# An attention stage with a hand-placed order, exponentials on the copy, and a mask made by TensorE

## Chip, cores and metric

One core of one Trainium2 chip runs the whole program in a single launch. The metric is the device time of one execution in microseconds (us), smaller being better. The engines are TensorE (PE, with its weight loads as PEld), VectorE (DVE), ScalarE (ACT), GpSimd (POOL) and SyncE (SP), whose queue starts most of the transfers.

## What is computed

Four layers follow each other on 16 batch elements of 256 x 256. The change lies in the third, an attention layer with an additive bias and a mask:

```
q, k, v = heads(x @ Wq + bq), heads(x @ Wk + bk), heads(x @ Wv + bv)   # 16 heads of 16
scores = einsum('bhqd,bhkd->bhqk', q / 4, k) + attention_bias          # 16 x 16 x 256 x 256
scores = where(src_mask, -inf, scores)                                 # the mask depends on the key alone
ctx = softmax(scores) @ v
x = x + (ctx @ Wo + bo)
```

Two layers run before it (conditioning and a routed feed-forward), and a feed-forward with a rotation after it. The mask is the same for all rows of queries of a batch element.

## The kernel before

The stages follow each other, each a block with one instruction stream per engine. In `attention` a batch element is 16 units. A unit is two heads by 128 queries by 256 keys (a 128x512 tile of scores), four units are a burst, four bursts a batch element; `x` counts units, `y` bursts, `b` batch elements. There are 64 bursts. All engines run in program order, and the order is written out by hand: one loop over slots, a slot per unit, in which each engine does its fixed list.

What happens to a unit or a burst, with its lines:

- `scores(y)` (L985, PE): twelve matmuls put the scores of the four units of a burst into PSUM banks 0 to 3. It waits until the bursts before have left these banks (`scored`).
- `add_bias(x)` (L1167, DVE): in two halves, minus (scores plus bias) into the tile `b_prob`, and its row minimum into `b_lowest`. The bias comes from memory, one transfer of 1 MB per burst (L891, SP) that waits for the burst four earlier to be scored. POOL adds the mask to the bias beforehand (L1249, `b_mask_sum`, two instructions per burst).
- `exps(x)` (L1078, ACT): exp(`b_lowest` - `b_prob`) in two halves, in place.
- `turn(x)` (L996, PE): four 128x128 transposes into one of two PSUM banks, so it waits for the copy of the unit two earlier.
- `copy_turned(x)` (L1085 on ACT for even units, L1175 on DVE for odd ones): the turned unit into `b_pT`.
- `apply(y)` (L1013, PE): 32 matmuls with `v`, which also give the row sums; `copy_ctx(y)` (L1093, ACT), `turn_back(y)` (L1023, PE), `sums(y)` and `norm(y)` (L1184, L1191, DVE) finish the burst.

Once per batch element come the turning of x, the projections to q, k and v, the turning of the context and the projection with Wo (L379 to L381 and L937 on PE), each with a copy of the high part on ACT and of the low part on DVE, all through one PSUM bank. POOL spreads the keys into `b_k_apart` (L1237), which waits for `k_low` on DVE (L1135); it adds the bias row `bo` to x (L1242), scales the mask (L1230), masks the four bursts, and after every second batch element splits an eighth of the next stage's weights into high and low parts (L1257, L1259), which I call the weight split.

Of the kernel before, what the change touches and what calls it, by code (L numbers as in the profile page):

```python
# [23 lines left out]
P = 128  # L24
B = 16
# [774 lines left out]

def attention(nc, a, t, ps):
# [9 lines left out]
    with ExitStack() as ctx:  # L811
# [12 lines left out]
        mask8 = [sb(f"b_mask8{l}", [P, TC, S], U8) for l in range(LANES)]  # L824
        mask_sum = [sb(f"b_mask_sum{l}", [P, TC, S]) for l in range(LANES)]
# [18 lines left out]
        score_mm, scored, exped = sem("b_score_mm"), sem("b_scored"), sem("b_exped")  # L844
        turned, applied = sem("b_turned"), sem("b_applied")
        copied = [sem("b_copied_act"), sem("b_copied_dve")]
# [5 lines left out]
        ONCE = 2 * LANES + 1  # L852
# [9 lines left out]
        def in_units(x):  # L862
            return 0 <= x < B * UNITS

        def in_batches(b):
            return 0 <= b < B

        SLOTS = range(-BU, (B + 1) * UNITS)

        def proj(k, when):  # L870

            b = k // UNITS + 1
            return b if k % UNITS == when and 1 <= b < B else None

        def done(k, when):

            b = k // UNITS - 1
            return b if k % UNITS == when and in_batches(b) else None

        def burst_after(k, slots):  # L880

            y = (k - slots) // BU
            return y if (k - slots) % BU == 0 and 0 <= y < B * BURSTS else None
# [3 lines left out]
        @block.sync  # L887
        def _(sp):
            def load_bias(y):
                b, m, c = burst_of(y)  # L890
                sp.dma_start(bias[:, y % BURSTS, :, :], a["fside_Bx16xSxS_0"][b, m * BH:(m + 1) * BH, c * P:(c + 1) * P, :]  # L891
                             .rearrange("h p k -> p h k")).then_inc(bias_in[y % BURSTS], 16)

            def load_mask(b):
                sp.dma_start(mask8[b % LANES][:, :, :], a["mask"][b, 0].rearrange("(c p) k -> p c k", p=P)
                             ).then_inc(mask_in[b % LANES], 16)

            sp.dma_start(head_rows[:, :], a["head_rows"]).then_inc(once_in, 16)
            for b in range(LANES):
                load_mask(b)  # L900
            for y in range(BURSTS):
                load_bias(y)
            sp.dma_start(ff_raw[:, :], a["ff"][:, 0:FP]).then_inc(ff_in, 16)
            for b in range(1, B):
                for y in range(BURSTS * b, BURSTS * (b + 1)):
                    sp.wait_ge(scored, 2 * BU * (y - BURSTS + 1))
                    load_bias(y)
                if b + 1 < B:
                    sp.wait_ge(q["mask"], b)
                    load_mask(b + 1)  # L910
                if b % LANES == 0:
                    sp.wait_ge(ff_lo, b // LANES)
                    sp.dma_start(ff_raw[:, :], a["ff"][:, FP * (b // LANES):FP * (b // LANES + 1)]).then_inc(ff_in, 16)

        @block.tensor
        def _(pe):
# [55 lines left out]
            def scores(y):  # L972
# [7 lines left out]
                if y:  # L980
                    pe.wait_ge(scored, 2 * BU * y)
                for s, (qh, kh) in enumerate(((0, 0), (0, 1), (1, 0))):
                    for e in range(BU):
                        row = e * 2 * HD
                        last = pe.matmul(ps[:, S_BANK + e, :], q_part[l][row:row + 2 * HD, qh, m, c * P:(c + 1) * P],  # L985
                                         k_apart[l][row:row + 2 * HD, m, kh, :, :].rearrange("p j s -> p (j s)"),
                                         start=(s == 0), stop=(s == 2))
                        if s == 2:
                            last.then_inc(score_mm, 1)

            def turn(x):
                pe.wait_ge(exped, 2 * (x + 1))
                if x >= 2:
                    pe.wait_ge(copied[x % 2], x // 2)
# [5 lines left out]
            def apply(y):  # L1000
# [6 lines left out]
                for unit_done in copied:  # L1007
                    pe.wait_ge(unit_done, BU // 2 * (y + 1))
# [20 lines left out]
            for k in SLOTS:  # L1029
                if k % BU == 0 and in_units(k + BU):  # L1030
                    scores(k // BU + 1)
                y = burst_after(k, BU + 1)
                if y is not None:
                    turn_back(y)
                for when, what, which in ((0, turn_x, proj), (2, queries, proj), (4, keys, proj), (6, turn_ctx, done),
                                          (8, output, done), (10, values, proj)):
                    b = which(k, when)
                    if b is not None:
                        what(b)
                if in_units(k + 2):  # L1040
                    turn(k + 2)
                y = burst_after(k, BU - 1)
                if y is not None:
                    apply(y)

        @block.scalar
        def _(act):
# [26 lines left out]
            def exps(x):  # L1074
                r = x % NP_
                for j in range(2):
                    act.wait_ge(scored, 2 * x + 1 + j)
                    act.activation(prob[:, r, j * S:(j + 1) * S], prob[:, r, j * S:(j + 1) * S], ACT.Exp,  # L1078
                                   bias=lowest[:, r, j:j + 1], scale=-1.0).then_inc(exped, 1)
# [17 lines left out]
            for k in SLOTS:  # L1097
                if in_units(k + 1) and (k + 1) % 2 == 0:
                    copy_turned(k + 1)
                y = burst_after(k, BU)  # L1100
                if y is not None:
                    copy_ctx(y)
                if in_units(k + 3):
                    exps(k + 3)
                for when, what, which in ((0, x_high, proj), (2, q_high, proj), (4, k_high, proj), (6, ctx_high, done)):
                    b = which(k, when)
                    if b is not None:
                        what(b)

        @block.vector  # L1110
        def _(dve):
# [43 lines left out]
            def add_bias(x):  # L1155
# [5 lines left out]
                if e == 0:  # L1161
                    dve.wait_ge(bias_in[y % BURSTS], 16 * (b + 1))
                    dve.wait_ge(bias_masked, y + 1)
# [7 lines left out]
            def copy_turned(x):  # L1171
                dve.wait_ge(turned, x + 1)
                if x >= NPT:
                    dve.wait_ge(applied, x // BU - 1)
                dve.tensor_copy(pT[:, x % NPT, :, :].rearrange("p j q -> p (j q)"), ps[:, T_BANK + x % 2, :]  # L1175
                                ).then_inc(copied[x % 2], 1)
# [23 lines left out]
            for k in SLOTS:  # L1200
                y = burst_after(k, BU + 2)
                if y is not None:
                    norm(y)
                if in_units(k + 4) and k % BU:
                    add_bias(k + 4)
                for when, what, which in ((1, x_low, proj), (3, q_low, proj), (5, k_low, proj), (7, ctx_low, done),
                                          (9, residual, done), (11, v_whole, proj)):
                    b = which(k, when)
                    if b is not None:
                        what(b)  # L1210
                if in_units(k + 1) and (k + 1) % 2 == 1:
                    copy_turned(k + 1)
                if in_units(k + 4) and k % BU == 0:
                    add_bias(k + 4)
                y = burst_after(k, BU + 1)
                if y is not None:
                    sums(y)

        @block.gpsimd
        def _(pool):  # L1220
            for l in range(LANES):
                pool.memset(v_tile[l][:, :, :, HD + 1:VT], 0.0).then_inc(once, 1)
                pool.memset(v_tile[l][:, :, :, HD:HD + 1], 1.0).then_inc(once, 1)
            pool.wait_ge(once, ONCE)

            for b in range(B):
                l = b % LANES

                pool.wait_ge(mask_in[l], 16 * (b // LANES + 1))
                pool.tensor_scalar(mask_sum[l][:, :, :], mask8[l][:, :, :], MASKED, 0.0, ALU.mult, ALU.add).then_inc(q["mask"], 1)  # L1230

                pool.wait_ge(q["k_lo"], b + 1)
# [7 lines left out]

                pool.wait_ge(q["x_mm"], b + 1)
                pool.tensor_tensor(t["x3"][:, b, :, :], t["x3"][:, b, :, :],  # L1242
                                   rows[:, ROWS["bo"]:ROWS["bo"] + 1, :].to_broadcast([P, TC, D]), ALU.add).then_inc(q["x3b"], 1)
                pool.wait_ge(q["mask"], b + 1)
                for y in range(BURSTS):
                    pool.wait_ge(bias_in[y], 16 * (b + 1))
                    for half in range(2):
                        part = bias[:, y, half * BU:(half + 1) * BU, :]
                        last = pool.tensor_tensor(part, part, mask_sum[l][:, y % TC:y % TC + 1, :]  # L1249
                                                  .to_broadcast([P, BU, S]), ALU.add)  # L1250
                    last.then_inc(bias_masked, 1)

                if b % LANES == LANES - 1:
                    i = b // LANES
                    pool.wait_ge(ff_in, 16 * i + 16)
                    eighth = slice(FP * i, FP * (i + 1))
                    pool.tensor_copy(t["ff"][:, 0, eighth], ff_raw[:, :]).then_inc(ff_hi, 1)  # L1257
                    pool.wait_ge(ff_hi, i + 1)
                    pool.tensor_tensor(t["ff"][:, 1, eighth], ff_raw[:, :], t["ff"][:, 0, eighth].bitcast(F32),  # L1259
                                       ALU.subtract).then_inc(ff_lo, 1)  # L1260
# [267 lines left out]
```

## Time and profile before

| | |
|---|---|
| median of 3 runs | 939.41 us (938.58 to 940.37) |
| the profiled execution | 936.65 us, of which 934.9 us are the span of its instructions |
| granted TensorE clock, mean over the span | 0.952 |
| attention, from its first scores to the end of its last residual add | 278 to 727 us |
| stage before / feed-forward after | 0 to 267 us / 727 to 935 us |

A profile has one line per instruction on each engine. An engine that stands idle before an instruction is shown with what released it. Busy time of PE is modelled and contains the time in which the last matmul drains.

### The profile page before, as it was taken

The page shows a single profiled execution, that of the slowest core. Times are in us where ns is not written, and L with a number is a line of the kernel's source. Part 1 is how long each engine was busy: PE and PEld are TensorE (multiplying, and loading weights), DVE is VectorE, ACT ScalarE, POOL GpSimd, SP SyncE. Part 2 cuts the span into 40 slices and gives each one's busy share as a digit, 9 for nine tenths or more (in the row PEclk, how much of TensorE's full clock was granted, in tenths as well). Part 3 has the DMA queues.
Part 4 walks back from the last instruction along what each step waited for, and adds up shares of the span by engine and source line. Part 5 has one row for each costly group of instructions (what it writes and reads, how often), then busy time and mean ns, then how long its engine had stood idle before and what let it go on. Part 6 is the DMA issues. An engine that isn't in the chain of part 4 may idle for free. (4 is left out here: it accounts for less than half of the span.)

```text
span 934.9 us, 21688 instructions
## 1 busy us (share of the span) xinstructions
PE 778.9 (83%) x7349; PEld 672.2 (72%) x7350; DVE 659.2 (71%) x2217; ACT 583.5 (62%) x1250; POOL 630.1 (67%) x527
## 2 busy tenths in 40 slices
PE   3669878779736888898888888888887799999996
PEld 2658667667535777777677777767765699999996
DVE  4367998998736788878788887878886545555542
ACT  2036555556316877777877777787775656666662
POOL 1134655666549998989899898889981255666653
PEclk9589989899977999999999999999999799999998
DMA  8610111010053555455555544555540000000000
GB/s 275 199 33 18 43 46 37 31 25 24 13 161 126 184 158 177 151 157 163 156 179 158 176 151 153 168 152 183 154 132 2 1 23 22 22 22 22 22 20 26
DMA packets 90001, 92.75 MB, mean 99 GB/s; under 512 B 7532, under 2 KB 85268, under 8 KB 89780
## 3 DMA queue, kind: packets, MB, share of 16 engines
q1 hardware_dynamic: 87860, 87.36, 29.9%
q10 hardware_dynamic: 1728, 3.15, 1.1%
q8 instruction: 53, 0.87, 0.4%
q0 software_dynamic: 320, 1.05, 0.3%
q14 instruction: 40, 0.33, 0.1%
HBM read 87.32 MB, written 4.23 MB: 98 GB/s over the span
## 5 line engine op out<-in xcount | busy, mean ns | idle before, releaser
L1249 POOL TENSOR_TENSOR b_bias<-b_bias,b_mask_sum 128x1024 f32<-128x1024 f32 x128 | 300.1, 2385 | 0.0
L1167 DVE CUSTOM_DVE_ANT_0 b_prob<-ps,b_bias 128x256 f32<-128x256 f32 x512 | 190.3, 419 | 62.4 <-PE ps L985 54.0
L1078 ACT ACTIVATE b_prob<-b_prob,b_lowest 128x256 f32<-128x256 f32 x512 | 224.5, 505 | 8.9 <-DVE b_lowest L1167 8.9
L996 PE MATMUL ps<-ident,b_prob 128*128 128x128 f32 x1024 | 153.0, 277 | 46.3 <-ACT b_prob L1078 23.5
L996 PEld LDWEIGHTS ps<-ident,b_prob 128*128 128x128 f32 x1024 | 115.3, 141 | 65.9 <-ACT b_prob L1078 57.4
L1085 ACT ACTIVATE b_pT<-ps 128x512 f32<-128x512 f32 x128 | 76.6, 598 | 36.1 <-PE ps L996 36.1
L1175 DVE COPY b_pT<-ps 128x512 f32<-128x512 f32 x128 | 87.6, 684 | 3.5 <-PE ps L996 1.3
L1237 POOL TENSOR_SCALAR b_k_apart<-b_k,b_of_pair 128x512 fp32r<-128x512 f32 x64 | 43.1, 692 | 47.3 <-DVE b_k L1135 47.3
L379 PE MATMUL ps<-c_h_part,w_ff 128*128 128x256 f32 x256 | 73.9, 289 | 0.8 <-DVE c_h_part L1404 0.8
L381 PE MATMUL ps<-c_h_part,w_ff 128*128 128x256 f32 x256 | 73.1, 286 | 0.0
L380 PE MATMUL ps<-c_h_part,w_ff 128*128 128x256 f32 x256 | 73.1, 286 | 0.0
L379 PE MATMUL ps<-w_ff,c_act_part 128*128 128x256 f32 x256 | 73.0, 285 | 0.0
L381 PE MATMUL ps<-w_ff,c_act_part 128*128 128x256 f32 x256 | 72.5, 283 | 0.0
L380 PE MATMUL ps<-w_ff,c_act_part 128*128 128x256 f32 x256 | 72.4, 283 | 0.0
L1013 PE MATMUL ps<-b_pT,b_v 128*32 128x128 f32 x2048 | 69.2, 276 | 0.9 <-DVE b_pT L1175 0.9
L1414 DVE TENSOR_TENSOR c_act_part<-c_act,c_act_part 128x512 fp32r<-128x512 f32 x64 | 47.3, 740 | 30.0 <-ACT c_act_part L1375 28.7
L985 PE MATMUL ps<-b_k_apart,b_q 32*128 32x512 f32 x768 | 62.8, 428 | 2.0 <-POOL b_k_apart L1237 2.0
L1013 PEld LDWEIGHTS ps<-b_pT,b_v 128*32 128x32 f32 x2048 | 52.0, 109 | 11.6 <-issue 11.6
L578 ACT ACTIVATE a_f<-a_v,shift,scale 128x256 f32<-128x256 f32 x64 | 34.9, 593 | 38.6 <-DVE a_v L701 38.4
L1444 POOL TENSOR_TENSOR x<-x,rows 128x512 f32 (+1 forms) x16 | 23.6, 1473 | 51.9 <-DVE c_norm L1397 51.9
L1358 ACT ACTIVATE c_h<-ps,vecs 128x256 f32<-128x256 f32 x32 | 16.3, 561 | 66.6 <-PE ps L1327 66.6
L759 POOL TENSOR_TENSOR a_st<-a_st,halves 128x1 f32<-128x1 f32 x32 | 24.5, 767 | 44.5 <-DVE a_st L692 44.5
(200 smaller groups left out, 2113.5 us busy)
## 6 DMA issues: line engine op xcount, KB each, us to landing
b_bias<-in_fside_Bx16xSxS SPq DMA_DIRECT2D x64, 1024.0 KB, 5.5
x_lane<-in_x SPq DMA_DIRECT2D x16, 256.0 KB, 2.7
out<-c_rot SPq DMA_DIRECT2D x16, 256.0 KB, 2.1
a_ada<-ada_scratch ACTq DMA_DIRECT2D x12, 256.0 KB, 3.2
b_ff_raw<-in_ff SPq DMA_DIRECT2D x8, 256.0 KB, 5.4
rows<-in_rows SPq DMA_DIRECT2D x1, 1152.0 KB, 12.6
p_w<-in_L_cond_W SPq DMA_DIRECT2D x1, 1024.0 KB, 9.4
w_sr_w<-in_sr_w SPq DMA_DIRECT2D x2, 512.0 KB, 7.7
```

What stands on the lines that cost most here:

```text
L379: pe.matmul(out, lhs[0], rhs[0], start=first, stop=False)
L380: pe.matmul(out, lhs[0], rhs[1], start=False, stop=False)
L381: return pe.matmul(out, lhs[1], rhs[0], start=False, stop=last)
L985: last = pe.matmul(ps[:, S_BANK + e, :], q_part[l][row:row + 2 * HD, qh, m, c * P:(c + 1) * P], k_apart[l][row:row + 2 * HD, m, kh, :, :]. ...
L996: last = pe.transpose(ps[:, T_BANK + x % 2, j * P:(j + 1) * P], prob[:, x % NP_, j * P:(j + 1) * P], t["ident"][:, :])
L1013: last = pe.matmul(ps[h * VT:(h + 1) * VT, V_BANK, g * P:(g + 1) * P], v_tile[b % LANES][:, kc, m * BH + head, :], pT[:, (BU * y + head // ...
L1078: act.activation(prob[:, r, j * S:(j + 1) * S], prob[:, r, j * S:(j + 1) * S], ACT.Exp, bias=lowest[:, r, j:j + 1], scale=-1.0).then_inc(e ...
L1085: act.activation(pT[:, x % NPT, :, :].rearrange("p j q -> p (j q)"), ps[:, T_BANK + x % 2, :], ACT.Copy).then_inc(copied[x % 2], 1)
L1167: dve.tensor_tensor_reduce(prob[:, r, j * S:(j + 1) * S], ps[:, S_BANK + e, j * S:(j + 1) * S], bias[:, y % BURSTS, 2 * e + j, :], -1.0, 3 ...
L1175: dve.tensor_copy(pT[:, x % NPT, :, :].rearrange("p j q -> p (j q)"), ps[:, T_BANK + x % 2, :]).then_inc(copied[x % 2], 1)
L1249: last = pool.tensor_tensor(part, part, mask_sum[l][:, y % TC:y % TC + 1, :] .to_broadcast([P, BU, S]), ALU.add)
L1414: dve.tensor_tensor(a_part[l][:, 1, 2 * j:2 * j + 2, :], act_[l][:, 2 * j:2 * j + 2, :], a_part[l][:, 0, 2 * j:2 * j + 2, :].bitcast(F32), ...
```

## The change

Only `attention` changes. The work of a unit keeps its shape, with these edits:

1. **Order.** The loop over slots is replaced by one over ticks, eight to a unit. Every kind of step has its own place in ticks, for units one per position in the burst. On each engine the steps run in the order of these places. `turn` of a burst's last two units now comes after the next burst's `scores`, `apply` of a burst two bursts behind `scores`, and the even units are copied by DVE, the odd ones by ACT. On POOL masks, keys and the weight split become separate steps.
2. **One unit of four (position 1)** has no `exps`. POOL takes the difference `b_lowest - b_prob` (`less_lowest`, two instructions of 128x256), the difference is turned, and ACT takes the exponential in the copy of the turned unit out of PSUM.
3. **One burst of four (the first of each batch element)** is not masked by POOL. TensorE adds the mask: four matmuls of a scaled identity with the mask row, in bf16, open the accumulation of its four score banks. POOL copies the mask to bf16 for it.
4. Counters are split by position, and the loads for the weight split move to odd batch elements.

```diff
+TICK = 8
+UNIT_AT = {
+    "bias": (-23, -31, -32, -35),
+    "exps": (-30, -67, -25, -26),
+    "less": (54, -32, 16, -22),
+    "turn": (-7, -8, -9, -2),
+    "copy": (-9, -10, -4, -14),
+}
+BURST_AT = {
+    "scores": -29, "apply": 54, "ctx_copy": 54, "ctx_back": 67, "sums": 60, "norm": 67, "mask": -87
+}
+BATCH_AT = {
+    "x_mm": -155, "x_hi": -160, "x_lo": -137, "q_mm": -113, "q_hi": -121, "q_lo": -101, "k_mm": -87,
+    "k_hi": -89, "k_lo": -78, "v_mm": -30, "v_in": -41, "keys": -59, "mask_bits": -58, "bo": -58,
+    "c_mm": 192, "c_hi": 187, "c_lo": 191, "o_mm": 208, "x4": 206, "ff": 51,
+}
...
+        def on_act(x):
+
+            return x % BU not in (0, 2)
+
+        def late(x):
+
+            return x % BU in (1,)
+
+        def product_mask(y):
+
+            return y % BURSTS in (0,)
...
-                if b % LANES == 0:
+                if b % LANES and b // LANES:
                     sp.wait_ge(ff_lo, b // LANES)
...
+                if product_mask(y):
+                    pe.wait_ge(q["mask"], b + 1)
+                    for e in range(BU):
+                        pe.matmul(ps[:, S_BANK + e, :], masked[:, :],
+                                  mask[l][:, :].rearrange("p (o s) -> p o s", o=1).to_broadcast([P, 2, S]),
+                                  start=True, stop=False)
...
             def turn(x):
-                pe.wait_ge(exped, 2 * (x + 1))
+                pe.wait_ge(exped[x % BU], 2 * (x // BU + 1))
...
                 act.activation(pT[:, x % NPT, :, :].rearrange("p j q -> p (j q)"), ps[:, T_BANK + x % 2, :],
-                               ACT.Copy).then_inc(copied[x % 2], 1)
+                               ACT.Exp if late(x) else ACT.Copy).then_inc(copied[x % BU], 1)
...
+            def less_lowest(x):
+
+                r = x % NP_
+                for j in range(2):
+                    part = prob[:, r, j * S:(j + 1) * S]
+                    pool.wait_ge(scored, 2 * x + 1 + j)
+                    pool.tensor_scalar(part, part, -1.0, lowest[:, r, j:j + 1], ALU.mult, ALU.add).then_inc(exped[x % BU], 1)
...
+            for k in TICKS:
+                for b in batches(k, "bo"):
+                    residual_bias(b)
+                for b in batches(k, "ff"):
+                    if b % LANES == LANES - 1:
+                        split_ff(b // LANES)
+                for b in batches(k, "keys"):
+                    keys_apart(b)
+                for y in bursts(k, "mask"):
+                    if not product_mask(y):
+                        mask_bias(y)
+                for b in batches(k, "mask_bits"):
+                    mask_bits(b)
+                for x in units(k, "less"):
+                    if late(x):
+                        less_lowest(x)
```

With these places the steady order around burst y is, on PE: `turn` of units 0 and 1 of y-1, `turn_back(y-3)`, `scores(y)`, `turn` of units 2 and 3 of y-1, `apply(y-2)`, and so on. On DVE: the biases of units 0 and 1, a copy, the biases of units 2 and 3, a copy, `sums` and `norm`. On POOL: `less_lowest` of unit 1 of y, then the mask of y+2. In the third burst of a batch element POOL has instead, after `less_lowest`: every second time the weight split, then keys, `bo` and the two mask instructions for the next batch element. The projections stand between these steps on PE, one or two a burst.

## Rows read from the trace of the kernel before

**Rows 1.** Windows: span, busy (count) of PE, PEld, DVE, ACT, POOL, clock, DMA.
```profile
462.99:490.25 27.26, 23.75 (x304) 19.56 (x304) 22.16 (x89) 21.18 (x51) 25.12 (x16) 1.00 0.51 159
490.25:517.49 27.24, 23.73 (x304) 19.52 (x304) 22.17 (x89) 21.17 (x51) 23.30 (x14) 1.00 0.54 168
```
**Rows 2.** Timeline of PE: scores of bursts 0, 4, 60 and 63 (start, us, engine).
```profile
278.07 0.97 PE L985 MATMUL ps<-b_k_apart,b_q 32*128 32x512 f32 x12 [1.98 <-POOL b_k_apart L1237]
...
309.85 0.97 PE L985 MATMUL ps<-b_k_apart,b_q 32*128 32x512 f32 x12
...
691.63 0.97 PE L985 MATMUL ps<-b_k_apart,b_q 32*128 32x512 f32 x12
...
709.43 0.98 PE L985 MATMUL ps<-b_k_apart,b_q 32*128 32x512 f32 x12
```
**Rows 3.** Timeline of one burst without projections; brackets: idle before, and releaser.
```profile
473.33 0.97 PE L985 MATMUL ps<-b_k_apart,b_q 32*128 32x512 f32 x12
...
474.23 0.66 PE L996 MATMUL ps<-ident,b_prob 128*128 128x128 f32 x4
474.32 0.42 DVE L1167 CUSTOM_DVE_ANT_0 b_prob<-ps,b_bias 128x256 f32<-128x256 f32 x1 [0.92 <-PE ps L985]
...
475.02 0.42 DVE L1167 CUSTOM_DVE_ANT_0 b_prob<-ps,b_bias 128x256 f32<-128x256 f32 x1
...
475.42 1.70 ACT L1078 ACTIVATE b_prob<-b_prob,b_lowest 128x256 f32<-128x256 f32 x4
...
476.37 0.65 PE L996 MATMUL ps<-ident,b_prob 128*128 128x128 f32 x4 [0.83 <-ACT b_prob L1078]
...
476.83 0.69 DVE L1175 COPY b_pT<-ps 128x512 f32<-128x512 f32 x1
477.06 0.60 ACT L1085 ACTIVATE b_pT<-ps 128x512 f32<-128x512 f32 x1
...
477.67 0.63 PE L996 MATMUL ps<-ident,b_prob 128*128 128x128 f32 x4 [0.64 <-DVE b_pT L1175]
...
478.22 1.08 PE L1013 MATMUL ps<-b_pT,b_v 128*32 128x128 f32 x32
...
479.23 0.97 PE L985 MATMUL ps<-b_k_apart,b_q 32*128 32x512 f32 x12
```
**Rows 4.** Timeline of PE: first matmul of a projection; the weight loads after it.
```profile
455.10 0.39 PE L379 MATMUL ps<-b_x,w_Wq 128*128 128x256 f32 x1 [0.47 <-DVE b_x L1114]
...
456.49 0.89 PEld L996 LDWEIGHTS ps<-ident,b_prob 128*128 128x128 f32 x8
```
**Rows 5.** Timeline of POOL over one batch element.
```profile
462.99 2.69 POOL L1237 TENSOR_SCALAR b_k_apart<-b_k,b_of_pair 128x512 fp32r<-128x512 f32 x4 [3.87 <-DVE b_k L1135]
465.65 1.28 POOL L1242 TENSOR_TENSOR x<-x,rows 128x512 f32<-128x512 f32 x1
466.89 18.75 POOL L1249 TENSOR_TENSOR b_bias<-b_bias,b_mask_sum 128x1024 f32<-128x1024 f32 x8
485.58 0.62 POOL L1257 CAST w_ff<-b_ff_raw 128x512 fp32r<-128x512 f32 x1
486.28 1.30 POOL L1259 TENSOR_TENSOR w_ff<-b_ff_raw,w_ff 128x512 fp32r<-128x512 f32 x1
487.67 0.62 POOL L1230 TENSOR_SCALAR b_mask_sum<-b_mask 128x512 f32<-128x512 uint8 x1
```
**Rows 6.** Groups by line on POOL, whole span: busy us, mean ns, idle before.
```profile
L791 POOL TENSOR_SCALAR a_z<-a_z,a_rs 128x256 f32<-128x256 f32 x32 | 14.9, 478 | 1.3 <-POOL a_rs L759 1.1
```
**Rows 7.** Transfers: issues, KB each, median us from issue to landing.
```profile
b_bias<-in_fside_Bx16xSxS SPq DMA_DIRECT2D x64, 1024.0 KB, 5.5
```
**Rows 8.** Timeline, start of the stage: POOL's first masks, DVE's first bias.
```profile
280.45 18.65 POOL L1249 TENSOR_TENSOR b_bias<-b_bias,b_mask_sum 128x1024 f32<-128x1024 f32 x8
285.27 0.42 DVE L1167 CUSTOM_DVE_ANT_0 b_prob<-ps,b_bias 128x256 f32<-128x256 f32 x1 [8.20 <-POOL b_bias L1249]
```
**Rows 9.** Timeline, end of the stage: the last residual add.
```profile
726.18 0.69 DVE L1153 TENSOR_TENSOR x<-ps,x 128x512 f32<-128x512 f32 x1 [2.27 <-PE ps L381]
```

More of the change, by code:

```diff
@@ L860, in bank_of, with masked_by_pool, units, bursts @@
             return X_BANK if b else at_first
[L862 to L883, printed above, removed]
+        def on_act(x):
[4 more added lines that the diff above has]
+            return y % BURSTS in (0,)
+        def masked_by_pool(y):
+            b, r = divmod(y, BURSTS)
+            return b * 3 + sum(not product_mask(e) for e in range(r + 1))
+        def units(k, what):
+            for e in range(BU):
+                x, rest = divmod(k - UNIT_AT[what][e], TICK)
+                if rest == 0 and x % BU == e and 0 <= x < B * UNITS:
+                    yield x
+        def bursts(k, what):
+            y, rest = divmod(k - BURST_AT[what], TICK * BU)
+            return range(y, y + 1) if rest == 0 and 0 <= y < B * BURSTS else ()
+        def batches(k, what, first=0):
+            b, rest = divmod(k - BATCH_AT[what], TICK * UNITS)
+            return range(b, b + 1) if rest == 0 and first <= b < B else ()
+        TICKS = range(-2 * TICK * UNITS, TICK * UNITS * (B + 2))
         block = ctx.enter_context(nc.Block())
@@ L1028, in _ @@
             pe.wait_ge(once, ONCE)
[L1029 to L1033, printed above, removed]
-                    turn_back(y)
[L1035 to L1044, printed above, removed]
+            for k in TICKS:
+                for x in units(k, "turn"):
+                    turn(x)
+                for y in bursts(k, "apply"):
+                    apply(y)
+                for y in bursts(k, "ctx_back"):
+                    turn_back(y)
+                for y in bursts(k, "scores"):
+                    scores(y)
+                for b in batches(k, "c_mm"):
+                    turn_ctx(b)
+                for b in batches(k, "k_mm", first=1):
+                    keys(b)
+                for b in batches(k, "o_mm"):
+                    output(b)
+                for b in batches(k, "q_mm", first=1):
+                    queries(b)
+                for b in batches(k, "v_mm", first=1):
+                    values(b)
+                for b in batches(k, "x_mm", first=1):
+                    turn_x(b)
         @block.scalar
@@ L1096, in _ @@
                 what(0)
[L1097 to L1101, printed above, removed]
-                    copy_ctx(y)
[L1103 to L1108, printed above, removed]
+            for k in TICKS:
+                for x in units(k, "copy"):
+                    if on_act(x):
+                        copy_turned(x)
+                for x in units(k, "exps"):
+                    if not late(x):
+                        exps(x)
+                for b in batches(k, "c_hi"):
+                    ctx_high(b)
+                for y in bursts(k, "ctx_copy"):
+                    copy_ctx(y)
+                for b in batches(k, "k_hi", first=1):
+                    k_high(b)
+                for b in batches(k, "q_hi", first=1):
+                    q_high(b)
+                for b in batches(k, "x_hi", first=1):
+                    x_high(b)
         @block.vector
@@ L1199, in _ @@
                 what(0)
-            for k in SLOTS:
-                y = burst_after(k, BU + 2)
-                if y is not None:
-                    norm(y)
[L1204 to L1216, printed above, removed]
+            for k in TICKS:
+                for x in units(k, "copy"):
+                    if not on_act(x):
+                        copy_turned(x)
+                for x in units(k, "bias"):
+                    add_bias(x)
+                for b in batches(k, "c_lo"):
+                    ctx_low(b)
+                for b in batches(k, "k_lo", first=1):
+                    k_low(b)
+                for y in bursts(k, "norm"):
+                    norm(y)
+                for b in batches(k, "q_lo", first=1):
+                    q_low(b)
+                for b in batches(k, "x4"):
+                    residual(b)
+                for y in bursts(k, "sums"):
                     sums(y)
+                for b in batches(k, "v_in", first=1):
+                    v_whole(b)
+                for b in batches(k, "x_lo", first=1):
+                    x_low(b)
         @block.gpsimd
@@ L1243, in _, with mask_bias @@
                                    rows[:, ROWS["bo"]:ROWS["bo"] + 1, :].to_broadcast([P, TC, D]), ALU.add).then_inc(q["x3b"], 1)
+            def mask_bias(y):
+                b, _m, c = burst_of(y)
                 pool.wait_ge(q["mask"], b + 1)
[L1245 to L1251, printed above, removed]
@@ new lines, in mask_bias, with split_ff @@
+                for half in range(2):
+                    part = bias[:, y % BURSTS, half * BU:(half + 1) * BU, :]
+                    last = pool.tensor_tensor(part, part, mask_sum[b % LANES][:, c:c + 1, :].to_broadcast([P, BU, S]), ALU.add)
+                last.then_inc(bias_masked, 1)
+            def split_ff(i):
+                pool.wait_ge(ff_in, 16 * i + 16)
+                eighth = slice(FP * i, FP * (i + 1))
+                pool.tensor_copy(t["ff"][:, 0, eighth], ff_raw[:, :]).then_inc(ff_hi, 1)
+                pool.wait_ge(ff_hi, i + 1)
+                pool.tensor_tensor(t["ff"][:, 1, eighth], ff_raw[:, :], t["ff"][:, 0, eighth].bitcast(F32),
+                                   ALU.subtract).then_inc(ff_lo, 1)
```

42 lines of the change are left out of this document (24 added, 18 removed).

## Prediction

> **What bounds the kernel now.** I read the windows first. Over two batch elements in mid-stage [rows 1] no engine is full: of 27.25 us PE is busy 23.7, DVE 22.2, ACT 21.2, POOL 23.3 or, with the weight split, 25.1. The clock is granted in full. So neither an engine nor the clock sets the pace, but the order in which the engines wait for each other. The scores of bursts 4 and 60 [rows 2] give the period over 14 batch elements: (691.63 - 309.85) / 14 = 27.27 us.
>
> The timeline of a burst without projections [rows 3] shows the waits. From scores to scores it takes 479.23 - 473.33 = 5.90 us. PE stands idle for 0.83 us until ACT has the exponentials of the next unit, and for 0.64 us until DVE has copied a bank. DVE in turn stands for 0.92 us until the scores come, since these are issued behind `apply`, and `apply` behind the transposes. It is a circle: scores, bias, exponential, transpose, copy, apply, scores. POOL isn't in it: it idles 3.87 us ahead of the keys [rows 5] until DVE has them, and a mask is always ready.
>
> **What each engine has to do per batch element afterwards.**
>
> PE. I take distances between starts, which hold no drain. Scores to the next transposes take 474.23 - 473.33 = 0.90; apply to scores 479.23 - 478.22 = 1.01, and the hop into apply 0.10 [rows 3]; eight transposes take 0.89, so a turned unit 0.45; a projection takes 456.49 - 455.10 = 1.39 [rows 4]. For `turn_back` I count half a unit, 0.22, and for the turning of x or of the context one unit. Sum: 4 x (0.90 + 4 x 0.45 + 0.22 + 1.11) + 4 x 1.39 + 2 x 0.45 = 22.6 us. The mask adds four matmuls of 512 columns. No bf16 matmul is in the trace. The nearest is the projection: twelve matmuls of 256 columns in 1.39, or 0.23 for 512 columns, hence 0.93. Below it lies half of that (0.46), above it the pace of the fp32 transposes, 0.11 for 128 columns, hence 1.8. I take 0.93: PE needs 23.5 us.
>
> DVE keeps all its instructions: 22.2 us.
>
> ACT loses eight exponentials of 256 columns, which follow each other at 1.70 / 4 = 0.42 [rows 3], so 21.2 - 3.4 = 17.8. The four copies that now take an exponential cost between a plain copy, 0.60, and two exponentials, 0.85; I take 0.60. Even the upper end adds 1.0 to an engine with 9 us to spare, so this edit costs nothing as long as PE or POOL is later.
>
> POOL loses one burst of masks, 18.75 / 4 = 4.69. It gains a copy of the mask of 256 columns; I take 0.5, between nothing and the 0.62 of the 512-column one [rows 5]. And it gains eight differences of 128x256. The nearest row is an instruction with the same form (one tile, one scalar per partition, two operations), 0.478 [rows 6]. Below lies half an instruction of the keys, 2.66 / 4 / 2 = 0.33; above, the two-tile add of 128x512, 1.24 [rows 5]. I take 0.48, so 0.96 a unit and 3.8 in all. POOL then needs 23.3 - 4.7 + 3.8 + 0.5 = 22.9 us, and 24.7 with the weight split.
>
> So the floor falls from a circle of 27.27 to 23.5 us (PE) and 24.7 us (POOL, every second time).
>
> **What the new order leaves of the waits.** I walk it with the distances above, t = 0 at the scores of a burst.
>
> A plain burst: DVE has the first scores at 0.99 and needs 0.69 a unit (474.32, 475.02), with one copy between: the last unit is scored at about 4.5, and the next scores can start. DVE meanwhile has a copy, `sums` and `norm`, about 1.1 us, which cover the 0.99 until these scores arrive. That is where the 0.92 us of DVE go. PE works through transposes of the older burst, apply and `turn_back` in these 4.5 us. Unit 0 is turned when its exponentials are there, at about 4, after apply rather than before it. So the two waits of PE go too, and such a burst could take 4.6 us on PE and DVE.
>
> It can't on POOL. POOL takes `less_lowest` of this burst and then a mask, 0.96 + 4.69 = 5.65 us, and is in order. The next `less_lowest` waits behind the mask, the transposes of that unit wait for it, and behind them on PE stand `turn_back` and the next scores, for which DVE waits. Bursts with projections need 5.4 to 6 us on PE anyway, so POOL and PE stay nearly level there.
>
> The tight place is the third burst, where POOL waits for the low part of the keys. By DVE's queue, every item counted as 0.69 and `sums` with `norm` as 0.5: the first scores with the mask come at 0.93 + 0.99 = 1.9; four units, two copies, one low part and `sums` with `norm` bring it to the second burst at 7.2, the same again to the third at 12.6, and three units, a copy and the low part of the keys to 16.0. On POOL follow keys 2.66, `bo` 1.24, mask 1.1, `less_lowest` 0.96: at 22.0. Then PE turns the unit (0.45), projects v (1.39), turns back (0.22) and starts the next scores, at 24.1. With the weight split POOL isn't back in time: its first difference is done at about 4.0 (two units after 1.9, and 0.7 behind them), two masks with two differences take it to 15.3, the split (487.67 - 485.58 = 2.1) to 17.4. The next scores start at 25.5. The mean is 24.8.
>
> How good is such a walk? For the plain burst of before it gives apply at 4.81 and the next scores at 5.82, where the rows have 4.89 and 5.90. I add 1 to 1.5%, and take **25.1 us** per batch element.
>
> Waits that are new and should cost nothing: the scores with the mask wait for POOL's copy of it, which stands in POOL's queue ahead of a difference that PE has waited for already. On SP the load for the weight split waits for a split finished a batch element earlier. A bias transfer is issued when the burst four earlier is scored and lands 5.5 us later [rows 7]; POOL wants it some 10 us after the issue. If that cover of 4 us went, POOL's mask and then `less_lowest` would be late by the rest.
>
> **Start and end.** Now the first bias add waits for POOL's first two mask instructions, at 285.27 [rows 8]. Afterwards the first burst has none, but `less_lowest` of it stands behind the mask of the second, so little is gained at once: by the walk 2 to 3 us up to burst 4. I take 2.4. From burst 60 to 63 it is 17.8 us now [rows 2] and 16.4 by the walk: 1.4 gained. At the end the last two applies now come behind the last transposes, with `norm` of the first between them: from the last scores to the last residual add 18.1 instead of 726.87 - 709.43 = 17.4 [rows 2, 9], 0.7 lost.
>
> **Sum.** 14 x (27.27 - 25.1) = 30.4; 30.4 + 2.4 + 1.4 - 0.7 = 33.5 us less. The profiled execution took 936.65 us, 2.8 below the median of the runs shown. It would take 903.2, and a median run 906.
>
> **The rivals.**
>
> *A. POOL sets the pace.* If a difference costs more than the row of its form, say the 0.67 of a 512-column one, POOL needs 8 x 0.19 = 1.5 us more, and every `less_lowest` is late. The period is then some 26.2 us, the gain 14 x 1.07 + 2.7 = 18, the time 922. For it: POOL has the least room, and each difference waits twice for DVE. Against it: the row has just this form.
>
> *B. Slower.* If a difference costs what two tiles of 512 columns cost, 1.24, POOL needs 8 x 0.76 = 6 us more. With the weight split every second time that is a mean of 23.8 + 6 = 29.8, a period 2.5 above today's: 15 x 2.5 = 38 us, the time 977. It decides from about 0.9 us a difference: there 23.8 + 3.4 makes today's 27.27. For it: POOL is the engine that gets the work, ahead of which nothing else of its kind stands in this stage. Against it: the one-tile rows are at 0.48 and 0.67.
>
> The Trainium skill, in "GPSIMD Engine Reference", section "Engine selection", speaks against giving GpSimd elementwise work, as it is about twice as slow with two inputs and about line rate with one. An estimate by that page, twice the 0.42 of ACT, puts a difference at 0.84, close to where B decides, and the period at about 27, the time at 935. The row of the one-input form, 0.478, agrees with the second half of that rule and not with the first.
>
> *C. Nothing comes of it.* The waits for ACT and DVE go, but the wait for `less_lowest` behind a mask of 4.7 us takes their place in each burst, and the period stays at 27.2: 939. That needs POOL to lose 3 us a batch element to hops. The POOL rows show instructions end to end, which speaks against it.
>
> *D. PE alone.* If the split costs nothing and the mask 0.46, the period comes down to 24.1: 14 us less than forecast, 892.
>
> **How the numbers follow.** Forecast 0.60 (897 to 914), A 0.24 (914 to 930), B 0.07, C 0.04, D 0.05. The likeliest case gives the time, 906. From 896 to 927 lie all of the forecast and most of A, some 0.82. A change under 0.2%, about 1.9 us, can't be told from none: faster 0.60 + 0.24 + 0.05 = 0.89, less a little of A; same 0.04; slower 0.08.
>
> **What would show it.** Right: a window of one batch element about 25 us long with PE over 0.93 busy; the mask matmuls about 0.23 apart; a difference about 0.48; PE's wait ahead of `turn` for ACT and DVE nearly gone, and what is left of it named after POOL's difference, longest in the third burst and above all with the weight split; DVE's wait for scores below 0.3 us a burst. Wrong: differences above 0.6, masks slower than 4.69 a burst, PE waiting for POOL in each burst, or POOL waiting for a bias transfer.

## The result and the profile after

The median went from 939.89 us (938.58 to 941.62, 4 runs) to 906.03 us (905.33 to 906.79, 4 runs): a ratio of 0.9639, interval 0.9621 to 0.9657. The profiled execution took 906.06 us with a span of 904.3, against 936.65 and 934.9 before.

The windows of two batch elements after, from mask matmul to mask matmul, the first with the weight split (columns as in [rows 1]):
```profile
461.04:486.60 25.56, 24.29 (x311) 19.79 (x308) 21.78 (x89) 18.41 (x42) 24.62 (x24) 1.00 0.64 196
486.60:510.91 24.31, 24.27 (x310) 19.77 (x308) 21.77 (x89) 18.41 (x42) 22.73 (x22) 1.00 0.51 160
```
Before, no engine was full [rows 1]. Now PE is busy for 24.27 of 24.31 us without the split. With it the same work takes 1.25 us longer, and POOL has 24.62 of 25.56.

The timeline of PE after (start, us, engine, group; brackets: idle before, and releaser): a burst with the mask, then the end of the batch element:
```profile
461.04 1.03 PE L1019 MATMUL ps<-b_mask,b_masked 128*128 128x512 bf16 x4
462.00 0.97 PE L1025 MATMUL ps<-b_k_apart,b_q 32*128 32x512 f32 x12
462.90 0.66 PE L971 MATMUL ps<-ident,x 128*128 128x128 f32 x4
463.40 1.04 PE L1036 MATMUL ps<-ident,b_prob 128*128 128x128 f32 x8
464.36 1.08 PE L1053 MATMUL ps<-b_pT,b_v 128*32 128x128 f32 x32
465.38 1.09 PE L1036 MATMUL ps<-ident,b_prob 128*128 128x128 f32 x8
466.31 0.38 PE L1063 MATMUL ps<-ident,b_ctxT 128*128 128x128 f32 x2
466.62 0.97 PE L1025 MATMUL ps<-b_k_apart,b_q 32*128 32x512 f32 x12
...
484.46 0.66 PE L1036 MATMUL ps<-ident,b_prob 128*128 128x128 f32 x4 [1.27 <-POOL b_prob L1288]
```
The waits for ACT and DVE that the plain burst had [rows 3] are gone here. The one wait left comes once in two batch elements, for POOL's difference, and its 1.27 us are the gap between the two windows. POOL's timeline says what that difference stood behind [rows 5]:
```profile
475.47 0.95 POOL L1288 TENSOR_SCALAR b_prob<-b_prob,b_lowest 128x256 f32<-128x256 f32 x2
476.36 0.62 POOL L1326 CAST w_ff<-b_ff_raw 128x512 fp32r<-128x512 f32 x1
477.06 1.29 POOL L1328 TENSOR_TENSOR w_ff<-b_ff_raw,w_ff 128x512 fp32r<-128x512 f32 x1
478.33 2.74 POOL L1305 TENSOR_SCALAR b_k_apart<-b_k,b_of_pair 128x512 fp32r<-128x512 f32 x4
481.01 1.30 POOL L1311 TENSOR_TENSOR x<-x,rows 128x512 f32<-128x512 f32 x1
482.24 0.42 POOL L1295 CAST b_mask<-b_mask 128x256 bf16<-128x256 uint8 x1
482.73 0.62 POOL L1296 TENSOR_SCALAR b_mask_sum<-b_mask 128x512 f32<-128x512 uint8 x1
483.46 0.95 POOL L1288 TENSOR_SCALAR b_prob<-b_prob,b_lowest 128x256 f32<-128x256 f32 x2
```
Split, keys, `bo` and mask follow each other without a gap, 7.0 us between two differences.

The starts of scores that answer to [rows 2] are 284.13, 312.42, 661.47 and 677.13, for bursts 0, 4, 60 and 63. So the period is (661.47 - 312.42) / 14 = 24.93 us, against 27.27. By places, profile against profile: up to burst 4's scores 2.6 us lost; 14 x (27.27 - 24.93) = 32.7 gained; from burst 60 to 63 15.66 instead of 17.80, 2.1 gained; from there to the end of the last residual add 18.6 instead of 17.4, 1.2 lost. That makes 31.0; the feed-forward behind takes 0.5 longer, and 30.6 lie between the two profiled executions. Of the 2.6 lost at the start 0.5 lie ahead of the stage: its first projection starts at 269.90 instead of 269.36, and in the profiles below anywhere from 269.2 to 272.4, though no edit touches what comes before.

### The profile page after: what moved, and what is told of

Read it like the earlier page. It is cut to its first block and busy times, and to the rows that moved or that the text cites. A ratio compares the mean times of both kernels' runs of the same rounds, so it can differ in the third digit from the quotient of the medians.

```text
span 904.3 us, 21912 instructions
## 1 busy us (share of the span) xinstructions
PE 792.0 (88%) x7413; PEld 678.7 (75%) x7414; DVE 653.7 (72%) x2217; ACT 539.5 (60%) x1122; POOL 622.4 (69%) x640
## 5 line engine op out<-in xcount | busy, mean ns | idle before, releaser
L1320 POOL TENSOR_TENSOR b_bias<-b_bias,b_mask_sum 128x1024 f32<-128x1024 f32 x96 | 226.9, 2385 | 0.1
L1218 DVE CUSTOM_DVE_ANT_0 b_prob<-ps,b_bias 128x256 f32<-128x256 f32 x512 | 186.9, 420 | 23.5 <-PE ps L1025 22.6
L1123 ACT ACTIVATE b_prob<-b_prob,b_lowest 128x256 f32<-128x256 f32 x384 | 173.1, 501 | 16.6 <-DVE b_lowest L1218 16.3
L1036 PEld LDWEIGHTS ps<-ident,b_prob 128*128 128x128 f32 x1024 | 111.9, 141 | 53.1 <-issue 32.4
L1288 POOL TENSOR_SCALAR b_prob<-b_prob,b_lowest 128x256 f32<-128x256 f32 x128 | 60.6, 484 | 16.1 <-DVE b_lowest L1218 14.4
L1500 DVE TENSOR_TENSOR c_act_part<-c_act,c_act_part 128x512 fp32r<-128x512 f32 x64 | 47.3, 740 | 30.4 <-ACT c_act_part L1461 29.3
```

Of the source, the lines that this page charges most:

```text
L1036: last = pe.transpose(ps[:, T_BANK + x % 2, j * P:(j + 1) * P], prob[:, x % NP_, j * P:(j + 1) * P], t["ident"][:, :])
L1218: dve.tensor_tensor_reduce(prob[:, r, j * S:(j + 1) * S], ps[:, S_BANK + e, j * S:(j + 1) * S], bias[:, y % BURSTS, 2 * e + j, :], -1.0, 3 ...
L1288: pool.tensor_scalar(part, part, -1.0, lowest[:, r, j:j + 1], ALU.mult, ALU.add).then_inc(exped[x % BU], 1)
L1320: last = pool.tensor_tensor(part, part, mask_sum[b % LANES][:, c:c + 1, :].to_broadcast([P, BU, S]), ALU.add)
```

## Experiments

| kernel | median (lowest to highest), us | ratio to before (interval) | period, bursts 4 to 60 |
|---|---|---|---|
| the whole change | 906.03 (905.33 to 906.79) | 0.9639 (0.9621 to 0.9657) | 24.93 |
| order alone | 901.35 (900.11 to 903.48) | 0.9592 (0.9572 to 0.9613) | 24.87 |
| the parts in the old order | 954.26 (952.89 to 954.88) | 1.0159 (1.0139 to 1.0179) | 28.27 |
| order and mask, no differences | 912.52 (910.05 to 914.25) | 0.9703 (0.9676 to 0.9730) | 25.46 |
| order and differences, no mask on PE | 980.72 (975.68 to 983.11) | 1.0411 (1.0377 to 1.0445) | 29.84 |
| whole, start mended | 902.90 (902.11 to 903.80) | 0.9602 (0.9583 to 0.9621) | 24.93 |
| order alone, same start edit | 902.43 (899.98 to 903.95) | 0.9596 (0.9573 to 0.9620) | 24.88 |
| whole, start, `bo` moved | 892.14 (891.21 to 894.39) | 0.9497 (0.9472 to 0.9522) | 24.25 |
| the same, split moved too | 895.63 (895.14 to 895.67) | 0.9527 (0.9507 to 0.9548) | 24.56 |
| whole, mask twice | 918.85 (915.90 to 920.55) | 0.9765 (0.9738 to 0.9793) | 25.79 |
| whole, differences twice | 966.75 (966.49 to 967.76) | 1.0285 (1.0263 to 1.0306) | 28.97 |

**Order alone.** ACT takes all exponentials, with a place of my own for those of position 1, and POOL masks all bursts, the first of a batch element at a place of my own too; its copy of the mask to bf16 falls away (not shown).
```diff
-    "exps": (-30, -67, -25, -26),
+    "exps": (-30, -19, -25, -26),
...
-            return x % BU in (1,)
+            return False
...
-            return y % BURSTS in (0,)
+            return False
...
+                for y in bursts(k - 32, "mask"):
+                    if y % BURSTS == 0:
+                        mask_bias(y)
```


> Order alone: the new places, but ACT takes the exponentials of all units and POOL masks all bursts. My theory (the old period was a circle made by the order, and what bounds afterwards is POOL's and PE's work): POOL has 23.4 us a batch element, 25.5 with the weight split, PE 22.6, so the period is 24 to 25.5 and the time 898 to 914, about that of the whole change. Rival (the two other edits bring the gain, by relieving ACT and POOL): the period stays above 26.3 and the time above 925.

It gains 39.0 us, more than the whole change. So the order is what makes this kernel faster. (Order alone keeps edit 4, the split counters and moved loads; the next experiment has edit 4 too, without the order, and gains nothing.) Which of the new places does it was not tried. The steady period is 24.87, next to the 24.93 of the whole, so in mid-stage the two parts together give back what they cost. The other 4 of the 4.7 us lie at the ends: burst 4's scores start at 309.61 instead of 312.42, though the stage starts 0.9 later, and bursts 60 to 63 take 14.35 instead of 15.66. Here PE still has short waits, as its list of waits shows (engine and line, waited for, us in total, times, longest; 350 to 600 us, some ten batch elements):
```profile
PE ps L1035 <- ACT b_prob L1122: 5.1, 26, 0.3
PE ps L1035 <- DVE b_pT L1225: 3.3, 5, 0.7
```
In the same stretch of the whole change PE waits for POOL alone:
```profile
PE ps L1036 <- POOL b_prob L1288: 6.3, 5, 1.3
```

**The parts in the old order.** All places are set so that PE, ACT and DVE run as before, and ACT copies the even units again; the differences go to position 2, where POOL has them in time.
```diff
-    "turn": (-7, -8, -9, -2),
+    "turn": (-13, -13, -13, -13),
...
-    "scores": -29, "apply": 54, "ctx_copy": 54, "ctx_back": 67, "sums": 60, "norm": 67, "mask": -87
+    "scores": -32, "apply": 28, "ctx_copy": 33, "ctx_back": 41, "sums": 45, "norm": 48, "mask": -87
...
-            return x % BU in (1,)
+            return x % BU in (2,)
```


> Both parts in the old order: the places give PE, ACT and DVE the very order of the kernel before, the unit of position 2 has its differences on POOL (even units are the ones that ACT copies there), the first burst of a batch element is masked by TensorE. Theory: the old circle scores, exponentials of units 0 and 1, transposes, apply, scores stays at 27.27 us, and the four mask matmuls lie on it: 0.95 more per batch element, 15 us, 947 to 957, slower than before. Rival (the two parts bring gain of their own by relieving ACT and POOL): under 928.

Slower by 14.0 us. Two windows of it, one batch element each:
```profile
394.52:422.74 28.22, 24.71 (x313) 19.81 (x309) 22.16 (x89) 18.12 (x42) 23.78 (x22) 1.00 0.47 152
422.74:450.97 28.23, 24.73 (x313) 19.86 (x309) 22.17 (x89) 18.11 (x42) 23.43 (x24) 1.00 0.52 162
```
ACT has 3 us less to do than in [rows 1] and it helps nothing: the batch element takes the old 27.27 plus 0.95, which is what the mask matmuls take. PE's waits over 350 to 600 us show that the circle stays; here they are in the kernel before
```profile
PE ps L996 <- DVE b_pT L1175: 12.7, 18, 1.0
PE ps L937 <- DVE b_k L1135: 8.4, 10, 0.8
PE ps L996 <- ACT b_prob L1078: 7.4, 9, 0.8
PE ps L379 <- DVE b_x L1114: 4.2, 9, 0.5
```
and here with the parts in the old order:
```profile
PE ps L1036 <- DVE b_pT L1226: 12.9, 18, 1.0
PE ps L971 <- DVE b_k L1185: 7.6, 9, 0.8
PE ps L1036 <- ACT b_prob L1123: 7.4, 9, 0.8
PE ps L379 <- DVE b_x L1164: 3.7, 8, 0.5
```
The mask lies on the circle. The two parts are worth a loss in the old order and, as shipped, about nothing in the new one.

**Order and mask without differences.** ACT takes the exponentials of position 1 again, from the place -19.
```diff
-            return x % BU in (1,)
+            return False
```


> Order and the mask by TensorE, exponentials all on ACT, no differences on POOL. My theory: POOL falls to 19.1 or 21.2 us a batch element and leaves the path, ACT rises to 21.2, PE at 23.5 sets a period near 24, time 890 to 900, faster than the whole change. Rival (ACT was the engine to relieve): ACT holds PE up again in each burst, period above 25.2, time above 910.

912.52: the rival's side. The mask alone adds 0.59 to the period of order alone; the differences then take 0.53 off. PE's waits over 350 to 600 us name ACT alone:
```profile
PE ps L1036 <- ACT b_prob L1123: 6.2, 29, 0.3
```
So the exponentials, at this place at least, do hold PE up in the new order, and the differences pay by taking them away. Another place for them was not tried.

**Order and differences without the mask on PE.** POOL masks all four bursts, as in order alone.
```diff
-            return y % BURSTS in (0,)
+            return False
```


> Order and differences on POOL, POOL masks all four bursts. My theory: POOL needs 27.2 us a batch element and 29.3 with the weight split, so it sets a period of about 28 to 28.5, time 945 to 958, slower than before. Rival (POOL isn't near a bound): under 915.

Slower, as expected, and by more than was put down. Windows of one batch element, and of one group of scores in it:
```profile
434.05:464.47 30.42, 26.34 (x305) 21.57 (x304) 22.03 (x89) 18.62 (x42) 28.77 (x25) 0.89 0.50 153
443.50:445.20 1.70, 1.70 (x14) 0.95 (x14) 0.52 (x3) 1.06 (x3) 1.70 (x2) 0.50 0.72 240
```
POOL has 28.77 us to do. PE's timeline shows what it waits for ahead of that group of scores:
```profile
442.03 1.11 PE L1035 MATMUL ps<-ident,b_prob 128*128 128x128 f32 x4 [2.53 <-POOL b_prob L1287]
442.93 0.63 PE L1062 MATMUL ps<-ident,b_ctxT 128*128 128x128 f32 x2
443.50 1.65 PE L1024 MATMUL ps<-b_k_apart,b_q 32*128 32x512 f32 x12
```
Behind the wait of 2.53 us the granted clock is at the lower of its two levels (1.2 GHz), and the scores take 1.65 instead of 0.97. What part of the loss is the clock's and what part POOL's work was not tried. The two parts belong together: the mask on PE makes the room on POOL that the differences need.

**Differences twice.** Each difference is first taken into a spare tile as well.
```diff
...
+                    pool.tensor_scalar(spare[:, (x // BU * 2 + j) % 4, :], part, -1.0, lowest[:, r, j:j + 1], ALU.mult, ALU.add)
                     pool.tensor_scalar(part, part, -1.0, lowest[:, r, j:j + 1], ALU.mult, ALU.add)
```


> The whole change, with each difference on POOL taken twice (once into a spare tile). Theory: POOL gets 8 x 0.48 = 3.9 us more per batch element and needs 26.8 or 28.9, so POOL sets the period, 28 to 29 with its waits, time 950 to 968: a difference of about twice the assumed price turns the change into a loss. Rival (POOL has room): under 915.

At double its price the difference turns the gain into a loss. PE waits for it from burst to burst, and longest in the third (timeline):
```profile
382.57 0.66 PE L1037 MATMUL ps<-ident,b_prob 128*128 128x128 f32 x4 [0.74 <-POOL b_prob L1292]
389.12 0.66 PE L1037 MATMUL ps<-ident,b_prob 128*128 128x128 f32 x4 [0.76 <-POOL b_prob L1292]
397.97 0.74 PE L1037 MATMUL ps<-ident,b_prob 128*128 128x128 f32 x4 [2.59 <-POOL b_prob L1292]
```
That is rival B at work; what kept it away is the 484 ns of a difference.

**Mask twice.** The four matmuls are issued a second time; the scores get the mask doubled.
```diff
+                    for e in range(BU):
+                        pe.matmul(ps[:, S_BANK + e, :], masked[:, :], ..., start=False, stop=False)
```


> The whole change, with the four mask matmuls issued twice (the mask is added twice). Theory: they stand at the end of the chain difference, transposes, v, turn_back, scores, so their 0.95 us are paid in full: 0.95 x 16 = 15 us more, 921. Rival (they lie beside POOL's or DVE's work): under 910.

12.8 us more, for 16 x 0.87 = 13.9 of added matmuls (415.92 to 416.79, first to second four). So work added to PE at this place is paid almost in full, beside POOL's work too.

**Start mended.** ACT's high copy of x for batch element 1 comes right behind the first exponentials instead of ahead of them.
```diff
                     if not late(x):
                         exps(x)
+                    if x == 0:
+                        x_high(1)
...
-                for b in batches(k, "x_hi", first=1):
+                for b in batches(k, "x_hi", first=2):
```


> The whole change, with ACT's first copy of the high part of x (batch element 1) put behind the first exponentials. Theory: in the changed kernel the first exponentials stand behind that copy and a table load of 1.28 us until 288.78, where DVE had their input at 286.2; the time falls by 2 to 3 us to about 903.5. Rival (the start is bound by POOL's first masks and differences): no change, 906.

3.1 us less, about as expected. ACT's timeline at the start of the stage, of the whole change:
```profile
275.31 0.84 ACT L1115 ACTIVATE b_k<-ps,vecs 128x256 fp32r<-128x256 f32 x2 [1.60 <-PE ps L381]
286.87 0.60 ACT L1095 ACTIVATE b_x<-ps 128x512 fp32r<-128x512 f32 x1 [10.72 <-PE ps L971]
287.48 1.28 ACT L1123 ACT_TABLE_LOAD   x1
288.78 1.70 ACT L1123 ACTIVATE b_prob<-b_prob,b_lowest 128x256 f32<-128x256 f32 x4
```
and with the start mended:
```profile
276.19 0.84 ACT L1115 ACTIVATE b_k<-ps,vecs 128x256 fp32r<-128x256 f32 x2 [1.36 <-PE ps L381]
277.05 1.28 ACT L1123 ACT_TABLE_LOAD   x1
287.17 0.91 ACT L1123 ACTIVATE b_prob<-b_prob,b_lowest 128x256 f32<-128x256 f32 x2 [8.84 <-DVE b_lowest L1220]
```
The table load stands behind a copy that waits for the turning of x. That turning now stands behind the first scores on PE, so the load falls into the time in which the exponentials could run. With the copy behind them the load ends at 278.33, 8.84 us before the first exponentials.

**Order alone with the same edit** (the two diffs together).

> Order alone (neither differences on POOL nor the mask by TensorE), with the start mended. Theory: the start is worth 2 to 3 us here too, 898 to 899.5; the period of 24.8 stays. Rival (the start of order alone isn't held by ACT's first copy): 901.

902.43 against 901.35, intervals overlapping: nothing, the rival's side. In order alone the copy (281.35) and the load (281.96) are ahead of the first bias (287.78) anyway, since there the first scores don't wait for a mask. The loss that the start edit takes back therefore belongs to the mask on PE, which holds back the scores, and through the turning of x the copy and the load. The two kernels with one part each agree: with the mask on PE and no differences the load starts at 289.40, with the differences and no mask on PE at 283.38.

**`bo` moved.** With the start mended, POOL adds `bo` behind the difference of the third burst instead of ahead of it.
```diff
-    "k_hi": -89, "k_lo": -78, "v_mm": -30, "v_in": -41, "keys": -59, "mask_bits": -58, "bo": -58,
+    "k_hi": -89, "k_lo": -78, "v_mm": -30, "v_in": -41, "keys": -59, "mask_bits": -58, "bo": -55,
```


> The whole change with the start mended as in the run before, and POOL's add of the row bo to x moved from ahead of the third burst's last difference to right behind it. Theory: the difference, and with it v, turn_back and the next scores, come 1.24 us earlier; the period goes from 24.9 to about 24.0, where PE's own 23.6 us stand next; the time to 889 to 894. Rival (PE's own work already sets the period every time, POOL's chain doesn't matter): within 3 us of 902.9.

892.14 us, the best of all, 10.8 under the start alone. Windows, with and without the split:
```profile
452.50:476.79 24.29, 24.27 (x310) 19.78 (x308) 21.77 (x89) 18.46 (x43) 23.53 (x24) 1.00 0.61 189
476.79:501.08 24.29, 24.29 (x311) 19.86 (x309) 21.93 (x89) 18.32 (x42) 23.97 (x22) 1.00 0.56 176
```
The split no longer costs anything, as 1.3 us of POOL stand behind what PE waits for, and PE is full. Against order alone with the start edit this is 10.3 us less. But order alone with `bo` moved was not tried, so how much of the 10.3 the two parts bring isn't shown. An estimate of what `bo` could bring there: order alone's waits for DVE, 3.3 us in some ten batch elements, come once per weight split and are about 5 us in sixteen; DVE in turn waits there for POOL's masked bias, 4.3 us, as often.

**The weight split moved as well**, by 22 ticks.
```diff
-    "c_mm": 192, "c_hi": 187, "c_lo": 191, "o_mm": 208, "x4": 206, "ff": 51,
+    "c_mm": 192, "c_hi": 187, "c_lo": 191, "o_mm": 208, "x4": 206, "ff": 73,
```


> As the run with bo moved, and the weight split also moved behind that difference. Theory: the third burst no longer waits for the split, but the next mask ends 2.1 us later and the first difference behind it is late by about 1.7, so the gain is given back: within 4 us of the run with bo alone. Rival (only the place of the split in the third burst matters): another 8 us faster.

3.5 us slower: PE waits for POOL again (3.3 us over 350 to 600). A full PE has nothing to gain from the move, and POOL's next mask and the difference behind it now come after the split: PE waits 0.66 us for that difference (at 484.33), once in two batch elements.

## Why the prediction came out, and where its steps missed

**Circle.** Right, but not all of it. Over 350 to 600 us PE waited 20.1 us for exponentials and copied banks before and waits 8.4 for them in order alone, and the parts without the order gain nothing. But another 12.6 us of PE's waits before stood once per batch element ahead of a turning (8.4) and of the projection to q (4.2), for low copies on DVE. The prediction, which walked a burst without projections, named none of these; in order alone they are gone too.

**PE's need, 23.5 us: mis-sized.** The mask is right (0.95 against 0.93; it starts at 486.60 and the scores at 487.55). But PE without a single wait takes 24.29 with `bo` moved (452.50 to 476.79), 0.8 more. By distances between starts there, the four projections take 5.94 us, where the prediction had 4 x 1.39 = 5.56, and the four `turn_back` 1.15, where it had 0.88. The other terms are within 0.1: scores 3.61, turns of x and of the context 0.93, transposes and `apply` 11.71, mask 0.96. The 1.39 ended at a weight load [rows 4], and the matmul behind it started later, at 456.58; `turn_back` at half a unit was a guess.

**The third burst on POOL.** With the split the walk gave 25.5 and the window has 25.56, for the reason it named: the last difference behind split, keys, `bo` and mask. Without the split the 24.1 came near 24.31, but for the wrong reason: PE was full there, not late for POOL. Of the 1 to 1.5% added on top of the 24.8 half a per cent was there; 24.93 instead of 25.1, 32.7 gained instead of 30.4.

**The difference on POOL.** Priced 0.48, measured 484 ns, in the groups by line (busy us, mean ns, idle before and its releaser):
```profile
L1130 ACT ACTIVATE b_pT<-ps 128x512 f32<-128x512 f32 x128 | 75.9, 593 | 25.6 <-PE ps L1036 25.0
L1288 POOL TENSOR_SCALAR b_prob<-b_prob,b_lowest 128x256 f32<-128x256 f32 x128 | 60.6, 484 | 16.1 <-DVE b_lowest L1218 14.4
```
So the row of the same form [rows 6] was the right one, and the rivals A and B fell with their price. The Trainium skill, "GPSIMD Engine Reference", section "Engine selection", has GpSimd at about line rate for one input and about twice as slow as VectorE for two. The trace agrees with both halves: with one tile of 128x256 and a scalar per partition POOL takes 484 ns (L1288), with two scalars DVE takes 408 (L1483 of the kernel after); an add of two tiles of 128x512 took POOL 1282 ns before (L1242) and DVE, with one of them in PSUM, 691 (L1153). The prediction's estimate of 0.84 put the doubling on an instruction with one tile, and took it from a time of ACT; its row of 0.478 has one input and does not speak against the two-input half.

**ACT.** The copy with the exponential costs what a plain one does: 593 ns, half of them exponentials, against 598 before; in the trace after, those with an exponential take 592 and those without 594. The Trainium skill, "ScalarE: Activation LUTs", section "What ACT_TABLE_LOAD costs", says that an activation runs at one element per cycle for every function, and the trace agrees. But the prediction gave ACT's relief no value (it weighed only what the edit costs ACT), and without the differences the period is 0.53 longer. That step was wrong for the new order and right only for the old one.

**DVE's wait for scores.** 1.7 us over the eight bursts of the two windows, 0.21 a burst, where below 0.3 was expected; it was 6.8 before.

**Start: wrong.** 2.4 us gained were expected up to burst 4, and 2.6 were lost, 2.0 of them in the stage. The walk took POOL's masks out of the way of the first bias and did not see what came in their place. The new mask of batch element 0 stands on POOL behind keys and `bo`, which end at 281.16, and is ready at 282.2 (before, it was scaled at 269.46, ahead of the keys). So PE's first mask matmul waits until 282.34. PE has been idle for 5.66 us, and from 282.34 to 285.82 the granted clock is 0.50: from the first mask matmul to the one behind the scores it takes 3.38 us instead of the 1.86 of the same work at 461.04. The first bias starts at 285.82, 0.55 later than before [rows 8], as the stage does. Then the table load delays the exponentials, which the start experiment shows as 3.1 us. What the low clock and the mask's place cost there was not tried by itself.

**Ends.** Bursts 60 to 63 gained 2.1 instead of 1.4, the tail lost 1.2 instead of 0.7. The 1.2 are no measure of the order: the last projection ran at a granted clock of 0.50 in this profile (692.00 to 694.90), and with the start mended, at 1.00, the same tail took 17.4, as before.

**Sum.** Expected 33.5 us off the profiled execution, measured 30.6: the period gave 2.3 more, the start 5.0 less. That the point of 906 fits the median is partly chance: the prediction's own profiled time was 903.2, and the 2.8 us that it added for the median of before did not come back after, whose profiled execution lies on its median.

Rival D's 892 was reached by another way than it had. Of its two conditions one came true with `bo` moved, that the split costs nothing; the mask stayed at 0.95 instead of 0.46, PE needed 24.29, and 3 of the us came from the start.

## What to carry to other kernels

Where no engine is full, split a change into its order and its parts, and run each alone: here the order gave all of the gain, and parts that are off the path in one order are on it in another. When work moves to an in-order engine, look at what stands ahead of its result in the queue at the tightest place; moving one unhurried instruction of 1.3 us behind it was worth ten. Walk the first round of a stage on its own, with table loads and the clock, as its waits are not those of the steady state.

## What was not expected of the hardware

A wait can cost PE more than its length. The granted clock was 0.50 in the matmuls behind 5.66 us idle at the start, behind a wait of 2.53 us for POOL that came right after one of 1.38 for DVE and four transposes in the kernel without the mask on PE, and behind one of 2.59 with the differences taken twice (398.50 to 401.50). Behind the 1.27 us of the whole change it stayed at 1.00. In the kernel without the mask on PE it was 0.89 over the whole batch element, and the twelve score matmuls took 1.65 us instead of 0.97.

ACT's table load, which no line of the kernel issues, didn't run when ACT was free but at its place in the queue: ACT stood idle for 10.72 us ahead of the copy, and the load of 1.28 us came after it.
